# Making the attention tiles of two graph layers in one VectorE pass instead of a ScalarE pass and a VectorE pass

## Chip, core and metric

The kernel runs on one core of one Trainium2 chip. The metric is the device time of one execution in microseconds (us). Engines are named as in the profile: PE is TensorE (matrix products), PEld its weight loads, DVE is VectorE, ACT is ScalarE, POOL is GpSimd, SP is SyncE, which issues nearly all DMAs.

## What is computed

Eight graphs of 1024 nodes with 128 features go through four layers, each followed by a residual sum and a layer norm. Layers 0 and 1 are graph attention with additive scores, layers 2 and 3 are masked dot-product attention with 4 heads. The core of layers 0 (8 heads of 16) and 1 (one head of 128):

```python
e_src = jnp.einsum('bhnf,hf->bhn', x_proj, a_src)
e_dst = jnp.einsum('bhnf,hf->bhn', x_proj, a_dst)
e = jax.nn.leaky_relu(e_src[..., :, None] + e_dst[..., None, :], ALPHA)
beta = jax.nn.softplus(beta_tilde)
e = e + (beta * jnp.log(prior + EPS))[:, None, :, :]
e = jnp.where(adj[None, None, :, :] > 0, e, neg_inf)
attn = jax.nn.softmax(e, axis=-1)
h = jnp.einsum('bhij,bhjf->bhif', attn, x_proj)
```

Layer 1 has the same form without the prior, with ALPHA 0.01 instead of 0.2, and a relu of the result. Layer 2 takes a softmax in each chunk of 128 keys, with scores clipped to ±10; layer 3 over all present keys.

## The kernel before

**Tiles.** exp of a leaky relu of a sum is the larger of two products, each of a row factor and a column factor. After a factor that the softmax divides out, what is left for a pair (j, i) is a maximum of `w_j * rho_i` and a constant `kappa` of the head, times the edge's weight. Columns j (sources) lie on the partitions, rows i (targets) along the free dimension. For layer 0 a tile is 128x1024, one per batch b, group g of four heads, block jt of 128 columns and head q of the group: 8 x 2 x 8 x 4 = 512 tiles. Each takes two steps in a ring of eight buffers. Stage `relu` on ScalarE (L902 to L915) computes relu(w_j * rho - kappa) from the row `rho`, which a DMA has broadcast to all partitions. Stage `mul` on VectorE (L1085 to L1096) adds kappa and multiplies by the edge weights, which are loaded per (b, g, jt) into one of three buffers `edges` (stage `edge`, L753). Stage `gmm` on TensorE (L1353) sums the four tiles of a jt with the values `vp` as weights, and so frees their ring buffers. The values carry a factor `gj`; the column that holds `gj` alone gives the denominator.

Layer 1 makes 8 units per batch in the same ring (stage `l1`, L1245 to L1261), each two blocks of 128x512: two VectorE passes `tensor_scalar` (times w_j, then the maximum with kappa, L1256), and one `scalar_tensor_tensor` (L1260) that multiplies by (absent == 0), read from an 8-bit tile `absent`. Stage `l1mm` (L1405) sums them with the tile as weights.

**Factors.** The row maxima of a batch go into `tops`; stage `tau` (L1171) makes the shift and the row bias `rb8`, `rowx` (L939) the rows and kappa, `nk` (L1186) minus kappa, `dm` (L1190) the column scores less their maximum, `wg` (L947) the exponentials `wj` and `gj`, `vp` (L1200) the values. `rowd` and `rho` (L740, L746) store the rows and load them broadcast, into five row buffers. For layer 1 the same is done by `top1`, `rho1`, `dm1`, `wg1` and `vm1`. Only layer 0 takes its rows through a DMA.

**Layers 2 and 3.** A unit is a block of 128 keys against 512 queries with four heads: scores and mask on TensorE (`sc`, L1454 and L1455), exponentials on ScalarE (`ex`, L1008), in layer 2 the clip on GpSimd (`clip`, L856), sums on TensorE (`den` L1462, `av` L1480 and L1483), reciprocals on ScalarE (`rc`), quotients on VectorE (`mu`, L1301). Layer 3 first needs the maximum of each row: `mx` on TensorE and `mxr` on VectorE (L1284).

**Order.** Nothing is scheduled at run time: each engine, and SyncE's queue of DMAs, runs a list written by a planner at build time (`stages` and `in_turn`). The planner gives each stage a due time, counted in slots of 230 us per batch, and the stages that it waits for. Layer 0 of batch n is due in slot n, layer 1 in slot n + 1, layer 2 in slot n + 2, layer 3 from slot n + 3. It then runs all engines against a table of costs (`WORK`) and landing times, taking on each engine the ready stage with the earliest due time. The result is a pipeline over batches: at the start there is only layer 0, at the end only layers 2 and 3. Once in a list, a stage holds up all behind it on its engine until its inputs are there.

## Time and profile before

| | us |
|---|---|
| median of 3 runs | 2104.61 |
| lowest, highest | 2102.19, 2105.41 |
| profiled execution | 2109.77 |
| its span, first to last instruction | 2108.0 |
| mean granted TensorE clock in the span | 0.937 of full |

The profile comes from one execution; its span leaves out 1.8 us around the instructions. Busy times are the union of an engine's instructions; matmuls are pipelined and overlap, so that their mean durations are longer than their steps. "Idle before" is the time that an engine stood still ahead of a group's instructions, with what ended it. A name with number L1095 is a line of the kernel.

### The profile page before, as it was taken

What the parts mean: (1) busy time and instruction counts of PE and PEld (TensorE: products, weight loads), DVE (VectorE), ACT (ScalarE), POOL (GpSimd) and SP (SyncE); (2) the same over time, 40 slices, a digit from 0 to 9 for tenths busy, and PEclk for the clock granted to TensorE, in tenths of its full rate; (3) what the DMA queues carried; (4) which work ended last, traced back from release to release, by engine and by line L of the source; (5) the groups of instructions that cost most, each with busy time, mean ns of one, the idle gap of its engine ahead of it and who ended that gap; (6) DMA issues with size and microseconds to landing.
All of it is one profiled execution on the core that took longest, in us unless ns stands there. A gap on an engine that the chain in (4) does not pass through costs nothing. (4 is left out here: it accounts for less than half of the span.)

```text
span 2108.0 us, 32535 instructions
## 1 busy us (share of the span) xinstructions
PE 1808.8 (86%) x11384; PEld 716.0 (34%) x11384; DVE 1677.4 (80%) x2835; ACT 1454.3 (69%) x2131; POOL 590.1 (28%) x412
## 2 busy tenths in 40 slices
PE   2466678868999988998899999998999899999787
PEld 1113322523253424343343424342343344323212
DVE  5989888998997899969997899779995884462441
ACT  4876598758769786788669776787668555566224
POOL 6000044512520354015510452015510451361000
PEclk6778899979999999999999999999999999999868
DMA  8554433154315431434224430442231313310200
GB/s 286 204 190 137 130 120 101 41 180 135 100 44 174 130 108 35 150 117 119 91 76 151 135 109 28 142 148 77 96 102 49 100 31 91 85 31 16 80 21 11
DMA packets 144577, 219.89 MB, mean 104 GB/s; under 512 B 9696, under 2 KB 85984, under 8 KB 144416
## 3 DMA queue, kind: packets, MB, share of 16 engines
q1 hardware_dynamic: 143264, 213.62, 32.8%
q10 hardware_dynamic: 1152, 4.19, 0.5%
q8 instruction: 92, 1.51, 0.3%
q14 instruction: 69, 0.57, 0.1%
HBM read 177.61 MB, written 40.11 MB: 103 GB/s over the span
## 5 line engine op out<-in xcount | busy, mean ns | idle before, releaser
L1095 DVE SCALAR_TENSOR_TENSOR ring<-ring,kap,edges 128x1024 f32<-128x1024 f32 x512 | 701.4, 1409 | 107.2 <-ACT ring L914 103.5
L914 ACT ACTIVATE ring<-rho,nkap,wj 128x1024 f32<-128x1024 f32 x512 | 613.4, 1241 | 128.2 <-PE psX L1361 85.0
L1008 ACT ACTIVATE pair<-psX 128x512 f32<-128x512 f32 x1024 | 541.5, 601 | 164.8 <-PE psX L1455 163.9
L856 POOL TENSOR_SCALAR pair<-pair 128x1024 f32<-128x1024 f32 x256 | 324.7, 1278 | 584.6 <-ACT pair L1008 584.5
L1454 PE MATMUL psX<-qs,ks 96*128 96x512 f16 (+1 forms) x1024 | 398.6, 389 | 36.4 <-DMA ks<-parts_d 9.0
L1455 PE MATMUL psX<-absent,identb 128*128 128x512 fp8e4 x1024 | 395.6, 386 | 0.0
L1361 PE MATMUL psX<-ring,vp 128*32 128x512 f32 x2048 | 280.5, 670 | 86.1 <-DVE ring L1095 60.6
L1284 DVE CUSTOM_DVE_ANT_0 psX<-psX,absrow 128x1024 f32<-128x1024 f32 x256 | 308.0, 1242 | 24.5 <-PE psX L1438 23.9
L1483 PE MATMUL psX<-pair,vals 128*32 128x512 f32 x2048 | 272.2, 603 | 4.6 <-DVE mcol L1284 2.4
L866 POOL TENSOR_TENSOR U<-U,chunk 128x512 f32<-128x512 f32 x112 | 174.3, 1556 | 250.3 <-DVE chunk L1301 240.9
L1454 PEld LDWEIGHTS psX<-qs,ks 96*128 96x128 f16 (+1 forms) x1024 | 101.0, 99 | 374.2 <-issue 199.3
L873 POOL TENSOR_TENSOR xb<-xb,bo 128x1024 f32<-128x1024 f32 x16 | 39.0, 2438 | 535.6 <-DMA xb<-xs_d 535.6
L1438 PE MATMUL psX<-ks,qs 96*128 96x512 f16 x512 | 156.9, 412 | 30.2 <-DMA ks<-parts_d 14.9
L1462 PE MATMUL psX<-pair,ones 128*32 128x512 f32 x1024 | 138.6, 612 | 40.7 <-POOL pair L856 36.0
L1020 ACT ACTIVATE den_log<-psX,consts 128x512 f32<-128x512 f32 x128 | 87.7, 685 | 108.8 <-PE psX L1462 108.3
L1361 PEld LDWEIGHTS psX<-ring,vp 128*32 128x32 f32 x2048 | 58.9, 117 | 251.3 <-issue 145.2
L1480 PE MATMUL psX<-pair,ones 128*32 128x512 f32 x1024 | 136.5, 605 | 3.4 <-ACT pair L1008 2.5
L1416 PE MATMUL psX<-U,ring 128*128 128x129 f32 x1024 | 127.6, 279 | 6.5 <-DVE ring L1260 3.6
L1416 PEld LDWEIGHTS psX<-U,ring 128*128 128x128 f32 x1024 | 122.3, 194 | 24.1 <-issue 12.4
L1455 PEld LDWEIGHTS psX<-absent,identb 128*128 128x128 bf16 x1024 | 101.6, 99 | 84.2 <-issue 9.2
L1310 DVE TENSOR_TENSOR U<-psX,rden 128x512 f32<-128x512 f32 x16 | 11.0, 688 | 144.0 <-ACT rden L1027 144.0
L1483 PEld LDWEIGHTS psX<-pair,vals 128*32 128x32 f32 x2048 | 59.1, 110 | 136.7 <-issue 121.8
(125 smaller groups left out, 1698.3 us busy)
## 6 DMA issues: line engine op xcount, KB each, us to landing
edges<-edge_d SPq DMA_DIRECT2D x128, 512.0 KB, 3.7
rho<-rows_d SPq DMA_DIRECT2D x64, 512.0 KB, 5.0
absrow<-absent_d SPq DMA_DIRECT2D x64, 256.0 KB, 2.6
xb<-xs_d SPq DMA_DIRECT2D x32, 512.0 KB, 4.4
parts_d<-hilo SPq DMA_DIRECT2D x32, 512.0 KB, 3.6
xs_d<-xb SPq DMA_DIRECT2D x24, 512.0 KB, 3.5
qs<-parts_d SPq DMA_DIRECT2D x48, 256.0 KB, 4.0
ks<-parts_d SPq DMA_DIRECT2D x48, 256.0 KB, 4.1
```

The source lines that it names most:

```text
L856: nc.gpsimd.tensor_scalar(tile, tile, math.exp(CLIP), math.exp(-CLIP), ALU.min, ALU.max).then_inc(s_clip, 1)
L866: nc.gpsimd.tensor_tensor(part, part, chunk[:, i % 2, :], ALU.add).then_inc(s_ad, 1)
L914: nc.scalar.activation(g_buf(stage), rho_buf(("rho", b, h)), ACT.Relu, bias=nkap[:, b % 2, h:h + 1], scale=wj[:, b % 2, jt, h:h + 1]).then ...
L1008: nc.scalar.activation(pair[:, 2 * (m % 2) + h // 2, (h % 2) * HALF:(h % 2 + 1) * HALF], slot(use), ACT.Exp)\
L1095: nc.vector.scalar_tensor_tensor(tile, tile, kap[:, b % 2, h:h + 1], edges[:, e % EDGES, :], ALU.add, ALU.mult).then_inc(s_mul, 1)
L1284: nc.vector.tensor_tensor_reduce(slot(use), slot(use), absrow[:, a % 2, :], 1.0, LOWEST_MAX, ALU.add, ALU.max, mcol[:, h * NT + it:h * NT ...
L1361: ins = mm(o[q * 32:(q + 1) * 32, i * HALF:(i + 1) * HALF], vp32[g][:, 17 * (4 * jt + q):17 * (4 * jt + q) + 32], g_buf(("relu", b, g, jt, ...
L1416: ins = mm(o[:, i * 2 * P:i * 2 * P + P + 1], tile[:, a * HALF + i * P:a * HALF + (i + 1) * P], vals1[:, j + a, :], start=(j + a == 0 and ...
L1438: ins = mm(o[:, c * HALF:(c + 1) * HALF], qs[3][0:ROWS, h, it * P:(it + 1) * P], ks[3][0:ROWS, h, c * HALF:(c + 1) * HALF], start=True, st ...
L1454: mm(o, ks[l][0:n_rows, h, jt * P:(jt + 1) * P], qs[l][0:n_rows, h, cols], start=True, stop=False)
L1455: mm(o, identb[:, :], absent[:, jt, cols], start=False, stop=True).then_inc(s_xw, 1)
L1483: ins = mm(o[h * 32:(h + 1) * 32, 0:HALF], vals[l][:, jt, h * HD:(h + 1) * HD], pair[:, 2 * m + h // 2, (h % 2) * HALF:(h % 2 + 1) * HALF] ...
```

## The change

The tile is divided by w_j, and w_j moves into the values. A tile of layer 0 becomes max(rho, cj) x edge, one `scalar_tensor_tensor` on VectorE from the row, the column floor cj = kappa / w_j and the edge weights; stage `relu` and its ScalarE pass go, and `mul` takes over its waits (row loaded, `wg` done, ring buffer free). `gj` becomes exp(score - maximum + 40), with the difference held above -120 so that nothing overflows; cj comes from `dc`, made in `dm` with two more instructions. Layer 1 does the same with max(rho1, cj1) x present, two passes of 128x512 per unit; `present` is a new 8-bit tile, made once by eight ScalarE passes (`pres`). kappa and its negative are no longer made. To find the space for `present`, the edge buffers go from three to two, and the rows move into unused partitions of `qs[2]`. The planner's slot is 215 instead of 230, and its costs are changed to match. The diff, without the declarations of tiles and semaphores and with unchanged context cut; lines inside functions stand 12 columns further left than in the file:

```diff
@@ -25,16 +25,18 @@
...
+SHIFT = 40.0
+DST_FLOOR = -120.0
...
-EDGES = 3
+EDGES = 2
 
 X_OF = {0: 0, 5: 0, 1: 1, 3: 1, 2: 2, 4: 2}
-SLOT = 230.0
+SLOT = 215.0
@@ -43,10 +45,10 @@
...
-    "act": dict(relu=1.14, gev=0.92, gev1=0.5, htc=0.92, rowc=1.0, rowx=1.15, wg=0.26, rs=0.48, xtc=0.92, rho1=1.12, wg1=0.22,
+    "act": dict(pres=1.1, gev=0.92, gev1=0.5, htc=0.92, rowc=1.0, rowx=1.15, wg=0.26, rs=0.48, xtc=0.92, rho1=1.12, wg1=0.22,
...
-    "dve": dict(mul=1.27, hn=1.0, xadd=1.12, xadd1=1.26, stat=2.25, gam=4.34, norm=2.15, top=1.4, tau=1.28, nk=0.08, dm=0.1,
-    vp=0.7, top1=1.3, dm1=0.08, vm1=0.65, l1=2.4, lo=1.2, vb=1.13, mxr=1.17, mu=0.62, absn=0.6, abs8=0.65, edm=1.2, lw=3.0),
+    "dve": dict(mul=1.25, hn=1.0, xadd=1.12, xadd1=1.26, stat=2.25, gam=4.34, norm=2.15, top=1.4, tau=1.28, dm=0.4,
+    vp=0.7, top1=1.3, dm1=0.25, vm1=0.65, l1=1.35, lo=1.2, vb=1.13, mxr=1.17, mu=0.62, absn=0.6, abs8=0.65, edm=1.2, lw=3.0),
@@ -81,8 +83,8 @@
...
-        self.tiles += [(("relu", n, g, jt, q), ("gmm", n, g, jt)) for jt in range(NT) for q in range(4)]
-        self.row_uses += [(("rho", n, 4 * g + q), ("relu", n, g, NT - 1, q)) for q in range(4)]
+        self.tiles += [(("mul", n, g, jt, q), ("gmm", n, g, jt)) for jt in range(NT) for q in range(4)]
+        self.row_uses += [(("rho", n, 4 * g + q), ("mul", n, g, NT - 1, q)) for q in range(4)]
@@ -250,15 +252,14 @@
...
-        step(t + 14.0, ("rowx", b), ("tau", b), ("rowc", b), when(b >= 2, "mul", b - 2, 1, NT - 1, 3))
-        step(t + 15.0, ("nk", b), ("rowx", b))
+        step(t + 14.0, ("rowx", b), ("tau", b), ("rowc", b))
...
 step(t + 1.5, ("wg", b, g), ("dm", b, g), ("vp", b, 0) if g else when(b, "vp", b - 1, 1),
-     when(b >= 2, "relu", b - 2, g, NT - 1, 3))
+     when(b >= 2, "mul", b - 2, g, NT - 1, 3))
@@ -268,12 +269,10 @@
...
     for q in range(4):
-        stage = ("relu", b, g, jt, q)
+        stage = ("mul", b, g, jt, q)
         older = (jt, q - 1) if q else (jt - 1, 3)
-        step(t + 3.0 * q, stage, ("rho", b, 4 * g + q), ("nk", b), ("wg", b, g), seq.tile_freed_by(stage),
-             when(older > (0, -1), "relu", b, g, *older))
-        step(t + 3.0 * q + 1.5, ("mul", b, g, jt, q), stage, ("edge", b, g, jt),
-             when(older > (0, -1), "mul", b, g, *older))
+        step(t + 3.0 * q + 1.5, stage, ("rho", b, 4 * g + q), ("wg", b, g), ("edge", b, g, jt),
+             seq.tile_freed_by(stage), when(older > (0, -1), "mul", b, g, *older))
@@ -353,6 +352,7 @@
...
+        step(100.0 + 10.0 * it, ("pres", it), ("abs8", it))
@@ -515,6 +515,7 @@
...
+        present = sb("present", [P, NT, N], F8)
@@ -533,7 +534,7 @@
...
-        rows = sb("rows", [8, N])
+        rows = qs[2][ROWS:ROWS + 8, 0:2, :].rearrange("p a n -> p (a n)").bitcast(F32)
@@ -898,21 +895,11 @@
...
-    elif name == "relu":
-        b, g, jt, q = key
-        h = 4 * g + q
-        if jt == 0:
-            act.wait_ge(*row_loaded(b, h))
-            if q == 0:
-                act.wait_ge(s_nk, b + 1)
-                act.wait_ge(s_wg, nth["wg", b, g])
-        user = seq.tile_freed_by(stage)
-        if user[0] == "eds":
-            act.wait_ge(s_adjT[user[1]], 32)
-        else:
-            act.wait_ge(s_gmm, sums_use[user])
-        nc.scalar.activation(g_buf(stage), rho_buf(("rho", b, h)), ACT.Relu,
-                             bias=nkap[:, b % 2, h:h + 1], scale=wj[:, b % 2, jt, h:h + 1]).then_inc(s_relu, 1)
+    elif name == "pres":
+        t, = key
+        act.wait_ge(s_abs8, t + 1)
+        nc.scalar.activation(present[:, t, :], absent[:, t, :], ACT.Identity, bias=ones[:, 0:1], saturate=False)\
+            .then_inc(s_pres, 1)
@@ -935,22 +922,21 @@
...
     elif name == "rowx":
         b, = key
         act.wait_ge(s_rb8, b + 1)
         act.wait_ge(*freed(("tops", b)))
-        if b >= 2:
-            act.wait_ge(s_mul, nth["mul", b - 2, 1, NT - 1, 3])
-        nc.scalar.activation(kap[:, b % 2, :], tau[:, b % 2, :], ACT.Exp, scale=-1.0).then_inc(s_kap, 1)
-        nc.scalar.activation(rows[:, :], rows[:, :], ACT.Exp, bias=rb8[:, :], scale=LAM[0]).then_inc(s_rows, 1)
+        nc.scalar.activation(rows, rows, ACT.Exp, bias=rb8[ROWS:ROWS + 8, :], scale=LAM[0]).then_inc(s_rows, 1)
     elif name == "wg":
         b, g = key
         act.wait_ge(s_dm, nth["dm", b, g])
         if b or g:
             act.wait_ge(*freed(("val", b, 0) if g else ("val", b - 1, 1)))
-        nc.scalar.activation(wj[:, b % 2, :, 4 * g:4 * g + 4], dm[:, :, :], ACT.Exp, scale=LAM[0])
-        nc.scalar.activation(gj[:, :, :], dm[:, :, :], ACT.Exp, scale=SLOPE[0]).then_inc(s_wg, 1)
+        if b >= 2:
+            act.wait_ge(s_mul, nth["mul", b - 2, g, NT - 1, 3])
+        nc.scalar.activation(cj[:, b % 2, :, 4 * g:4 * g + 4], dc[:, :, :], ACT.Exp)
+        nc.scalar.activation(gj[:, :, :], dm[:, :, :], ACT.Exp, bias=consts[:, 2:3]).then_inc(s_wg, 1)
@@ -970,17 +956,17 @@
...
-        nc.scalar.activation(kap1[:, :], tau1[:, :], ACT.Exp, scale=-1.0).then_inc(s_kap1, 1)
         nc.scalar.activation(rho_buf(stage), slot(("bc", b, 1)), ACT.Exp, bias=rb1[:, :], scale=LAM[1])\
             .then_inc(free_sem(("bc", b, 1)), 1)
     elif name == "wg1":
         b, half = key
         act.wait_ge(s_dm1, 2 * b + half + 1)
+        act.wait_ge(s_rb1, b + 1)
         cols = slice(4 * half, 4 * half + 4)
         if b and half == 0:
             act.wait_ge(s_gmm, sums_use["l1mm", b - 1, 7])
-        nc.scalar.activation(wj1[:, cols], dm1[:, cols], ACT.Exp, scale=LAM[1])
-        nc.scalar.activation(gj1[:, cols], dm1[:, cols], ACT.Exp, scale=SLOPE[1]).then_inc(s_wg1, 1)
+        nc.scalar.activation(cj1[:, cols], dm1[:, cols], ACT.Exp, bias=ntau1[:, :], scale=-LAM[1])
+        nc.scalar.activation(gj1[:, cols], dm1[:, cols], ACT.Exp, bias=consts[:, 2:3]).then_inc(s_wg1, 1)
@@ -1088,12 +1074,17 @@
         e = edge_no[b, g, jt]
         if q == 0:
             dve.wait_ge(s_edge[e % EDGES], 16 * (e // EDGES + 1))
-            if jt == 0:
-                dve.wait_ge(s_kap, b + 1)
-        tile = g_buf(("relu", *key))
-        dve.wait_ge(s_relu, nth["relu", b, g, jt, q])
-        nc.vector.scalar_tensor_tensor(tile, tile, kap[:, b % 2, h:h + 1], edges[:, e % EDGES, :],
-                                       ALU.add, ALU.mult).then_inc(s_mul, 1)
+        if jt == 0:
+            dve.wait_ge(*row_loaded(b, h))
+            if q == 0:
+                dve.wait_ge(s_wg, nth["wg", b, g])
+        user = seq.tile_freed_by(stage)
+        if user[0] == "eds":
+            dve.wait_ge(s_adjT[user[1]], 32)
+        else:
+            dve.wait_ge(s_gmm, sums_use[user])
+        nc.vector.scalar_tensor_tensor(g_buf(stage), rho_buf(("rho", b, h)), cj[:, b % 2, jt, h:h + 1],
+                                       edges[:, e % EDGES, :], ALU.max, ALU.mult).then_inc(s_mul, 1)
     elif name == "hn":
         b, g = key
         use = ("ut", b, g)
@@ -1176,17 +1167,14 @@
...
-        link(nc.vector.tensor_tensor(tau[:, i, :], tops[:, i, 0:8], tops[:, i, 8:16], ALU.add))
-        link(nc.vector.tensor_scalar(tau[:, i, :], tau[:, i, :], LAM[0], -TAU_START, ALU.mult, ALU.add))
-        link(nc.vector.tensor_scalar(tau[:, i, :], tau[:, i, :], 0.0, None, ALU.max))
-        link(nc.vector.scalar_tensor_tensor(rbias[:, :], tops[:, i, 8:16], LAM[0], tau[:, i, :],
-                                            ALU.mult, ALU.subtract))
-        link(nc.vector.tensor_tensor(rbias[0:8, :], rbias[0:8, :], identf[0:8, 0:8], ALU.mult))
-        nc.vector.tensor_reduce(rb8[:, :], rbias[0:8, :], AX.X, ALU.add).then_inc(s_rb8, 1)
-    elif name == "nk":
-        b, = key
-        dve.wait_ge(s_kap, b + 1)
-        nc.vector.tensor_scalar(nkap[:, b % 2, :], kap[:, b % 2, :], -1.0, None, ALU.mult).then_inc(s_nk, 1)
+        link(nc.vector.tensor_tensor(ntau[:, i, :], tops[:, i, 0:8], tops[:, i, 8:16], ALU.add))
+        link(nc.vector.tensor_scalar(ntau[:, i, :], ntau[:, i, :], -LAM[0], TAU_START - SHIFT, ALU.mult, ALU.add))
+        link(nc.vector.tensor_scalar(ntau[:, i, :], ntau[:, i, :], -SHIFT, None, ALU.min))
+        link(nc.vector.scalar_tensor_tensor(rbias[:, :], tops[:, i, 8:16], LAM[0], ntau[:, i, :],
+                                            ALU.mult, ALU.add))
+        r8 = slice(ROWS, ROWS + 8)
+        link(nc.vector.tensor_tensor(rbias[r8, :], rbias[r8, :], identf[r8, r8], ALU.mult))
+        nc.vector.tensor_reduce(rb8[r8, :], rbias[r8, :], AX.X, ALU.add).then_inc(s_rb8, 1)

@@ -1194,9 +1182,14 @@
...
-        nc.vector.tensor_tensor(dm[:, :, :], l3d(slot(use))[:, :, 64:68],
-                                tops[:, b % 2, 8 + 4 * g:12 + 4 * g].unsqueeze(1).broadcast_to([P, NT, 4]),
-                                ALU.subtract).then_inc(s_dm, 1)
+        dve.wait_ge(s_rb8, b + 1)
+        link(nc.vector.tensor_tensor(dm[:, :, :], l3d(slot(use))[:, :, 64:68],
+                                     tops[:, b % 2, 8 + 4 * g:12 + 4 * g].unsqueeze(1).broadcast_to([P, NT, 4]),
+                                     ALU.subtract))
+        link(nc.vector.tensor_scalar(dm[:, :, :], dm[:, :, :], DST_FLOOR, None, ALU.max))
+        nc.vector.scalar_tensor_tensor(dc[:, :, :], dm[:, :, :], -LAM[0],
+                                       ntau[:, b % 2, 4 * g:4 * g + 4].unsqueeze(1).broadcast_to([P, NT, 4]),
+                                       ALU.mult, ALU.add).then_inc(s_dm, 1)

@@ -1219,18 +1212,20 @@
...
-            link(nc.vector.tensor_tensor(tau1[:, :], top1[:, 0:1], top1[:, 1:2], ALU.add))
-            link(nc.vector.tensor_scalar(tau1[:, :], tau1[:, :], LAM[1], -TAU_START, ALU.mult, ALU.add))
-            link(nc.vector.tensor_scalar(tau1[:, :], tau1[:, :], 0.0, None, ALU.max))
-            nc.vector.scalar_tensor_tensor(rb1[:, :], top1[:, 0:1], LAM[1], tau1[:, :], ALU.mult, ALU.subtract)\
+            link(nc.vector.tensor_tensor(ntau1[:, :], top1[:, 0:1], top1[:, 1:2], ALU.add))
+            link(nc.vector.tensor_scalar(ntau1[:, :], ntau1[:, :], -LAM[1], TAU_START - SHIFT, ALU.mult, ALU.add))
+            link(nc.vector.tensor_scalar(ntau1[:, :], ntau1[:, :], -SHIFT, None, ALU.min))
+            nc.vector.scalar_tensor_tensor(rb1[:, :], top1[:, 0:1], LAM[1], ntau1[:, :], ALU.mult, ALU.add)\
-        nc.vector.tensor_tensor(dm1[:, 4 * half:4 * half + 4].unsqueeze(2), v[:, :, P:P + 1],
-                                top1[:, 0:1].unsqueeze(1).broadcast_to([P, 4, 1]), ALU.subtract).then_inc(s_dm1, 1)
+        d1 = dm1[:, 4 * half:4 * half + 4]
+        link(nc.vector.tensor_tensor(d1.unsqueeze(2), v[:, :, P:P + 1],
+                                     top1[:, 0:1].unsqueeze(1).broadcast_to([P, 4, 1]), ALU.subtract))
+        nc.vector.tensor_scalar(d1, d1, DST_FLOOR, None, ALU.max).then_inc(s_dm1, 1)

@@ -1249,16 +1244,13 @@
         cols = slice(half * HALF, (half + 1) * HALF)
         if u == 0:
             dve.wait_ge(*freed(("bc", b, 1)))
-            dve.wait_ge(s_kap1, b + 1)
             dve.wait_ge(s_wg1, 2 * b + 2)
+            dve.wait_ge(s_pres, NT)
         dve.wait_ge(s_gmm, sums_use[seq.tile_freed_by(stage)])
         for i in range(2):
-            ins = nc.vector.tensor_scalar(tile[:, i * HALF:(i + 1) * HALF], rho_buf(("rho1", b))[:, cols],
-                                          wj1[:, j + i:j + i + 1], kap1[:, :], ALU.mult, ALU.max)
-        link(ins)
-        t2 = tile.rearrange("p (a n) -> p a n", a=2)
-        nc.vector.scalar_tensor_tensor(t2, absent[:, j:j + 2, cols], 0.0, t2, ALU.is_equal, ALU.mult)\
-            .then_inc(s_l1, 1)
+            ins = nc.vector.scalar_tensor_tensor(tile[:, i * HALF:(i + 1) * HALF], rho_buf(("rho1", b))[:, cols],
+                                                 cj1[:, j + i:j + i + 1], present[:, j + i, cols], ALU.max, ALU.mult)
+        ins.then_inc(s_l1, 1)
     elif name == "lo":
         l, b, m = key
         use = (("q", "k")[m], l, b)
@@ -1359,7 +1351,7 @@
...
-                         g_buf(("relu", b, g, jt, q))[:, i * HALF:(i + 1) * HALF],
+                         g_buf(("mul", b, g, jt, q))[:, i * HALF:(i + 1) * HALF],

```

## Rows read from the trace of the kernel before

**Rows 1.** The page: span, and busy time of each engine

```profile
span 2108.0 us, 32535 instructions
...
PE 1808.8 (86%) x11384; PEld 716.0 (34%) x11384; DVE 1677.4 (80%) x2835; ACT 1454.3 (69%) x2131; POOL 590.1 (28%) x412
```

**Rows 2.** Windows: busy of PE, PEld, DVE, ACT, POOL; PEclk, DMA, GB/s; last L1095 alone

```profile
0.00:600.00 600.00, 422.05 (x2549) 176.54 (x2550) 529.09 (x757) 429.89 (x526) 175.64 (x115) 0.85 0.44 143
600.00:1616.00 1016.00, 947.61 (x6238) 380.87 (x6241) 902.71 (x1524) 781.53 (x1156) 294.03 (x199) 0.99 0.35 107
1616.00:2108.00 492.00, 439.12 (x2603) 158.60 (x2595) 245.60 (x555) 242.85 (x451) 120.44 (x99) 0.93 0.18 51
...
600.00:1616.00 1016.00, 404.71 (x287) 0.99 0.35 107
```

**Rows 3.** Waits of PE, 0 to 600 us, then 600 to 1616: total, times, longest

```profile
PE psX L1361 <- DVE ring L1095: 50.7, 25, 5.0
...
PE psX L1462 <- POOL pair L856: 17.0, 19, 1.9
PE psX L1361 <- DVE ring L1095: 9.9, 11, 1.9
```

**Rows 4.** The chain that ended last, its last 130 us: start, us, what

```profile
1984.09 4.58 DMA ks<-parts_d
...
1995.87 1.12 DVE psX L1284
...
2028.63 1.81 DMA qs<-mrow
...
2091.09 1.07 PE psX L1480 x8
2095.38 2.53 PE psX L1496 x16
```

**Rows 5.** Groups by line: busy, mean ns, idle before and its releaser

```profile
L1095 DVE SCALAR_TENSOR_TENSOR ring<-ring,kap,edges 128x1024 f32<-128x1024 f32 x512 | 701.4, 1409 | 107.2 <-ACT ring L914 103.5 <-DMA edges<-edge_d 3.0
L914 ACT ACTIVATE ring<-rho,nkap,wj 128x1024 f32<-128x1024 f32 x512 | 613.4, 1241 | 128.2 <-PE psX L1361 85.0 <-PE psX L1416 41.0 <-DMA rho<-rows_d 2.1
...
L1260 DVE SCALAR_TENSOR_TENSOR ring<-absent,ring 128x1024 f32<-128x1024 fp8e4 x64 | 87.9, 1374 | 2.2
...
L1256 DVE TENSOR_SCALAR ring<-rho,wj,kap 128x512 f32<-128x512 f32 x128 | 86.3, 715 | 2.4 <-PE psX L1361 2.4
```

**Rows 6.** Durations of single lines, ns, min/median/max; first L1095 from 50 to 150; L1260 also by stage

```profile
L1095 DVE SCALAR_TENSOR_TENSOR ring<-ring,kap,edges x68: 1275/1280/1286, 51.1 to 147.6; 128x1024 f32<-128x1024 f32 x68
...
L1095 DVE SCALAR_TENSOR_TENSOR ring<-ring,kap,edges x512: 1252/1279/3406, 51.1 to 1616.1; 128x1024 f32<-128x1024 f32 x171
...
L914 ACT ACTIVATE ring<-rho,nkap,wj x512: 1220/1232/1342, 49.7 to 1614.8; 128x1024 f32<-128x1024 f32 x171
...
L1256 DVE TENSOR_SCALAR ring<-rho,wj,kap x128: 531/541/1502, 199.8 to 1727.0; 128x512 f32<-128x512 f32 x128
...
L1260 DVE SCALAR_TENSOR_TENSOR ring<-absent,ring x64: 1224/1226/2172, 200.8 to 1728.5; 128x1024 f32<-128x1024 fp8e4 x64
...
L1260 DVE SCALAR_TENSOR_TENSOR ring<-absent,ring x23: 1224/1226/1941, 200.8 to 597.1; 128x1024 f32<-128x1024 fp8e4 x23
...
L1260 DVE SCALAR_TENSOR_TENSOR ring<-absent,ring x33: 1224/1226/2172, 602.1 to 1538.8; 128x1024 f32<-128x1024 fp8e4 x33
...
L1301 DVE TENSOR_TENSOR chunk<-psX,rden x112: 656/684/693, 291.9 to 1911.2; 128x512 f32<-128x512 f32 x112
```

**Rows 7.** GpSimd's clip: its line, and beside tiles in the timeline

```profile
L856 POOL TENSOR_SCALAR pair<-pair x256: 1029/1040/2816, 258.2 to 1904.7; 128x1024 f32<-128x1024 f32 x128
...
1010.90 4.99 POOL L856 TENSOR_SCALAR pair<-pair 128x1024 f32<-128x1024 f32 x3
...
1011.03 3.96 DVE L1095 SCALAR_TENSOR_TENSOR ring<-ring,kap,edges 128x1024 f32<-128x1024 f32 x2
```

**Rows 8.** Waits of DVE and ACT, whole span; the third from 0 to 600 us

```profile
DVE ring L1095 <- ACT ring L914: 103.5, 66, 5.9
...
ACT ring L914 <- PE psX L1361: 85.0, 53, 5.3
ACT ring L914 <- PE psX L1416: 41.0, 41, 2.3
...
DVE ring L1095 <- ACT ring L914: 15.8, 11, 5.9
DVE ring L1095 <- DMA edges<-edge_d: 3.0, 1, 3.0
```

**Rows 9.** Small steps: linked instructions in the timeline, and three lines

```profile
1113.00 0.17 DVE L1179 TENSOR_TENSOR tau<-tops 128x8 f32<-128x8 f32 x1
1113.20 0.17 DVE L1180 TENSOR_SCALAR tau<-tau 128x8 f32<-128x8 f32 x1
...
L945 ACT ACTIVATE kap<-tau x8: 192/204/241, 22.6 to 1342.8; 128x8 f32<-128x8 f32 x8
...
L966 ACT ACTIVATE xT<-psX x24: 1001/1010/1027, 169.3 to 1967.5; 128x1024 f32<-128x1024 f32 x24
...
L1189 DVE TENSOR_SCALAR nkap<-kap x8: 152/152/401, 23.9 to 1344.4; 128x8 f32<-128x8 f32 x8
```

**Rows 10.** Tiles back to back; edge and row loads, the second and third before 100 us

```profile
122.20 9.66 DVE L1095 SCALAR_TENSOR_TENSOR ring<-ring,kap,edges 128x1024 f32<-128x1024 f32 x8
...
edges<-edge_d SPq DMA_DIRECT2D x11, 512.0 KB, 5.2
rho<-rows_d SPq DMA_DIRECT2D x9, 512.0 KB, 6.8
...
DMA to landing us min/median/max: 3.1/3.7/9.3
...
DMA to landing us min/median/max: 3.3/5.0/9.4
...
rho<-rows_d SPq DMA_DIRECT2D x64, 512.0 KB, 5.0
```

40 lines of the change are left out of this document (18 added, 22 removed).

## The prediction, made before the changed kernel was run

> **What bounds the kernel now.** I read the busy shares first: TensorE 86% of the span, VectorE 80%, ScalarE 69% [rows 1]. No engine is full, so the span has to be cut into stages. The windows [rows 2] show three. Up to 600 us VectorE works 529 us of 600 and TensorE 422, at a granted clock of 0.85: the layers 0 and 1 of the first batches cost much VectorE and little TensorE, and layers 2 and 3, which fill TensorE, can't start yet. From 600 to 1616 us (the last layer 0 tile) TensorE is busy 948 of 1016 us and VectorE 903. From 1616 to the end VectorE is half idle and TensorE works 439 of 492 us. So the end is set by how soon VectorE hands TensorE its work in the first stage, and by TensorE itself afterwards. TensorE stands idle 178 us in the first stage, 68 in the second, 53 in the third (the window less the busy time). In the waits [rows 3] it stood 50.7 us in the first stage for layer 0 tiles, in the second 17.0 for GpSimd's clip and 9.9 for tiles: many small waits, none that is large. The last 110 us are the last batch's layer 3 alone; the chain [rows 4] goes through its parts' DMAs, the maxima and the units, none of which is edited.
>
> **Layer 0 tiles.** 512 relu passes of ScalarE go, 613.4 us of its 1454 [rows 5]. The 512 VectorE passes stay, one for one, same operation kind, same size, both tensors in SBUF. What does one cost? Mean 1409 ns, but median 1279 and longest 3406 [rows 5, 6]. From 50 to 150 us, with ScalarE's relus running beside them and GpSimd's first clip still to come at 258 us, 68 of them lie between 1275 and 1286 ns [rows 6, 7]. Where GpSimd's clip runs beside, two took 3.96 us together and three clips 4.99, against a clip's median of 1.04 [rows 7]. So it is GpSimd that stretches them, not ScalarE; taking the relus off ScalarE makes no tile cheaper. I cost the 512 passes at no change (if ScalarE were behind the stretch, 512 x 0.13 = 67 us of VectorE would come free; the 68 passes speak against it). The Trainium skill, "SBUF — State Buffer", section on which engines contend, has the same rule: a VectorE instruction with two SBUF inputs shares a port pair with a GpSimd instruction that reads SBUF, and ScalarE has ports of its own. By that rule too the stretch of the tiles stays.
>
> What goes on VectorE's side is the wait for the relu: 103.5 us in 66 waits, 15.8 us in 11 waits of the first stage [rows 8]. A tile used to need buffer free, relu (median 1.232 us [rows 6]), product; now buffer free, product. Each wait is shorter by the relu, so of 15.8 us some 11 x 1.23 = 13 us go in the first stage, and some 68 of the 103.5 in the rest. But ScalarE's own waits for the buffers, 85.0 + 41.0 us behind the sums of layers 0 and 1 [rows 8], pass to VectorE, where the maxima, quotients and norms of layers 2 and 3 now queue behind a tile that waits. The relu's length is a cushion that nearly covers them: 94 waits x 1.23 = 116 us of 126.
>
> **Layer 1 tiles.** 64 units. Before, two clamp passes 128x512 and one mask pass 128x1024: (86.3 + 87.9) / 64 = 2.72 us per unit [rows 5]; undisturbed 2 x 0.541 + 1.226 = 2.31 [rows 6], so 0.41 is stretch over three instructions. After, two passes of 128x512 with two SBUF inputs. No such row exists; half of the 1.226 is 0.613 (an end), the 128x512 product of two tensors takes 0.684 [rows 6], and I take that as it has the same number of elements and its own fixed part. Two make 1.37, plus two thirds of the stretch, 0.28: 1.65. Gain 1.08 us per unit; ends 0.94 (all the stretch stays) and 1.49 (half the mask pass each, no stretch). Of the units 23 lie before 600 us, 33 in the second stage, 8 in the third. First stage 23 x 1.08 = 25 us of VectorE, second 36.
>
> Here the rows speak against part of the change: the clamp pass took 0.541 us for 512 elements, the mask pass 1.226 for 1024 [rows 6], so the passes that go are the cheap ones. Whoever priced by elements (2048 before, 1024 after) would halve 2.72, expect 1.36 per unit and 31 us in the first stage instead of 25. The Trainium skill, "VectorE: DVE Perf Modes", section on mode 2x_2P, says that a float32 tensor-scalar instruction within SBUF can use both read ports and one with two tensors can't. By that rule too it is the dear kind that stays; it says a factor of two, of which the trace shows only a part, and the sum by the rule would lose another few us in the first stage.
>
> **Small steps.** dm gets two more linked instructions in 16 places, dm1 one more in 16, nk (8) goes: 40 more. Linked small instructions follow each other every 0.20 us [rows 9]: 8 us of VectorE, 3 of it in the first stage. ScalarE loses 16 exponentials of about 0.21 us [rows 9] and gains eight `present` passes of 128x1024; ScalarE's pass of that size takes 1.01 to 1.23 [rows 6, 9], so 8 to 10 us, due when the relus of the first stage would have kept it busy: hidden in the 77 us that one batch's 64 relus leave (613.4 / 8). If that cover were gone, layer 1 of batch 0 (first tile 200 us) would wait. The added waits (dm for rb8, wg for the tiles of two batches earlier, wg1 for rb1) are for things done earlier on the same queue: nothing. The rows' move into spare partitions of qs costs nothing.
>
> **Buffers.** Edge buffers go from three to two. A load may start when the tiles two before are made, and must land during four passes: eight passes in a row took 9.66 us, so 4.83 for four [rows 10]. The loads land in 3.7 us (median), 5.2 in the first 100 us, 9.3 at most [rows 10], with 3.0 us of stall in all so far [rows 8]. So where tiles are made back to back the loads just miss: 5.2 + 0.32 to issue is 0.7 over, and that holds for some dozen loads; later 12 us lie between loads (16 per some 196 us of a batch, 1565 us over 8), which covers them. I take 5 us; ends 0 and 12 loads x (9.3 + 0.32 - 4.83) = 57. The row buffers come free after the product instead of the relu: later by a pass or so, with landings of 5.0 us median, 6.8 in the first 100 [rows 10]: 3 us. SyncE's queue holds the other loads behind an edge load that waits; I see none that is late by that.
>
> **The sum.** First stage: 25 + 13 - 3 - 5 - 3 = 27 us. There VectorE is the bound, and every us that it saves TensorE's work starts earlier. Second stage: VectorE has 36 us less to do and loses most of its wait, ScalarE loses 287 of the 512 relus (356 us of its 782 [rows 2, 5]) and answers at once when scores are ready, which also feeds the clip. TensorE's own work doesn't shrink, so only its 68 us of idle time can go; I take half, 34. Ends: 0 and 68. Third: 2. Together 63. The planner's tables and the slot of 215 instead of 230 reorder every queue; no row shows what that brings, and it is part of why the range is wide. The profiled execution took 2109.77, 5.2 above the median of the three runs: 2109.8 - 63 = 2047, by the median's scale 2041.6, say 2041.
>
> **The rivals.** (1) TensorE is already the bound after 600 us, its small waits come from the order of its queue, and only the first stage pays: 27 + 2 = 29 us, 2076. For it: 93% busy; against: the stage's idle time has names (clip, tiles) that hang on ScalarE and VectorE. Chance 0.18. (2) More comes: the second stage's idle time goes whole and the first stage's wait for tiles (50.7) too: 68 + 51 = 119, 1986. Chance 0.09. (3) Slower: the two edge buffers. SyncE issues in a written order, with loads and stores of layers 2 and 3 between the edge loads, and an edge load that comes late now stops VectorE, with everything behind the tile. The mechanism decides when the mean stall over 128 loads passes 63 / 128 = 0.5 us; at 0.8 us it costs 102 and gives 2105 + 39 = 2144. For it: landings up to 9.3 and a cover cut from 9.66 to 4.83; against: one stall of 3.0 us so far. Chance 0.08. (4) No change: the cushion fails, VectorE takes over ScalarE's 126 us of waits for buffers whole, 22 more than the 103.5 it loses, which with the other costs eats the first stage's gain: about 2105. It is also where it would land if the reordered queues ate the gain. Chance 0.05. That the change doesn't do what it says would show as ScalarE still making 512 passes; nothing speaks for it.
>
> **How the numbers follow.** The forecast has 0.60 and spans 2000 to 2070 by its own ends. The range has to take in rival 1, whose ends reach 2090, and most of rival 2: 1992 to 2092 leaves out rivals 3 and 4 and the edge of 2, under 2 in 10. Below 2100.4 (0.2% less, about what a measurement of this kernel tells from no change) lie the forecast and rivals 1 and 2: 0.87; within 0.2% rival 4: 0.05; slower rival 3: 0.08.
>
> **What would show it.** ScalarE's busy time at 840 to 860 us, VectorE's at 1600 to 1620, tiles' median still 1.28 and mean near 1.41; layer 1 units at 1.65; the last layer 0 tile by 1560 us instead of 1616; TensorE's busy share near 89% with its busy time as before or, from a higher clock in the first stage, a little less. Wrong: VectorE waiting for DMA edges over 30 us (rival 3), VectorE waiting for TensorE's sums over 60 us (rival 4), the last tile early and yet the end hardly moved (rival 1).

## The result, and the profile after

The changed kernel takes 2080.36 us (median of 4 runs, 2077.35 to 2084.39), the kernel before 2105.01 beside it: ratio 0.9887, 95% interval 0.9864 to 0.9910, so 24 us less. The forecast was 63 us less, 2041. The profiled execution took 2077.69 us; its span went from 2108.0 to 2075.9 us. All ratios below are to the kernel before on the same chip; a difference of 0.01 between two ratios is 21 us.

The page's busy line and the windows of the three stages, as [rows 1, 2]:

```profile
span 2075.9 us, 32002 instructions
...
PE 1802.4 (87%) x11384; PEld 713.4 (34%) x11384; DVE 1630.8 (79%) x2811; ACT 899.5 (43%) x1611; POOL 588.5 (28%) x413
```

```profile
0.00:600.00 600.00, 429.37 (x2577) 179.91 (x2577) 526.30 (x760) 185.80 (x303) 181.75 (x116) 0.86 0.44 142
600.00:1616.00 1016.00, 957.69 (x6354) 384.34 (x6351) 873.07 (x1526) 483.99 (x883) 292.64 (x202) 1.00 0.36 110
1616.00:2076.00 460.00, 415.38 (x2459) 149.11 (x2457) 231.42 (x527) 229.70 (x427) 114.07 (x96) 0.93 0.18 50
```

ScalarE works 900 us instead of 1454, VectorE 1631 instead of 1677, TensorE as much as before. ScalarE's busy time falls by 555 us, not by the relus' 613 (the prediction had asked for 840 to 860): the busy times of groups that overlap are counted once in an engine's sum. TensorE's idle time in the first stage went only from 178 to 171 us, in the second from 68 to 58. The last layer 0 tile starts at 1590 us, 26 us earlier than before; the prediction had asked for 1560. The groups of the two tile lines, as [rows 5], and layer 1's line by itself, as [rows 6]:

```profile
L1086 DVE SCALAR_TENSOR_TENSOR ring<-rho,cj,edges 128x1024 f32<-128x1024 f32 x512 | 698.0, 1409 | 119.0 <-PE psX L1353 58.7
...
L1251 DVE SCALAR_TENSOR_TENSOR ring<-rho,cj,present 128x512 f32<-128x512 f32 x128 | 121.2, 999 | 0.0
```

```profile
L1251 DVE SCALAR_TENSOR_TENSOR ring<-rho,cj,present x128: 732/740/1769, 199.4 to 1687.1; 128x512 f32<-128x512 f32 x128
```

The layer 0 tile costs the same 1409 ns as before. A layer 1 unit costs 121.2 / 64 = 1.89 us, against 2.72 before. And VectorE's idle time ahead of the layer 0 tiles did not fall: 119.0 us, 107.2 before. What it waited for ahead of them (total us, times; before, the list was led by the relu, [rows 8]):

```profile
  PE psX L1353: 58.7, 22
  DMA edges<-edge_d: 50.6, 9
  PE psX L1408: 8.4, 5
```

The wait for the relu is gone; in its place stand 58.7 + 8.4 us for the sums of layers 0 and 1, by which TensorE frees the ring buffers, and 50.6 us for edge loads, which had been 3.0. Both pass the marks that the prediction had set as signs of its rivals 3 and 4 (edges over 30 us, sums over 60). Five of the nine edge stalls, 35.5 us, lie after 600 us, where I had expected none. One of them in the timeline of SyncE's queue, then of VectorE (start, us, engine, line; the bracket is idle time before):

```profile
1098.79 0.38 SPq L807 DMA_DIRECT2D parts_d<-hilo  x1
1105.78 1.26 SPq L815 DMA_DIRECT2D ks<-parts_d  x3
1107.09 0.91 SPq L757 DMA_DIRECT2D edges<-edge_d  x2
```

```profile
1102.65 1.28 DVE L1086 SCALAR_TENSOR_TENSOR ring<-rho,cj,edges 128x1024 f32<-128x1024 f32 x1
1112.37 3.67 DVE L1086 SCALAR_TENSOR_TENSOR ring<-rho,cj,edges 128x1024 f32<-128x1024 f32 x3 [8.44 <-DMA edges<-edge_d]
```

SyncE stores q/k parts at 1098.8 and waits for the store to land (6.9 us after its issue), since the loads of `ks` right behind it read what it wrote. Those go out at 1105.8, and only then, at 1107.1, the edge loads that stand behind them. The last tile before it had been made by 1103.9; VectorE stands still 8.44 us. This comes back once per batch: the five stalls after 600 us end at 655, 883, 1112, 1340 and 1565 us, each behind the same store.

Where the time came from can be read off the first layer 3 maximum and the first one of the sixth batch (line of the maxima, min/median/max ns, then first and last start in us; second row of each kernel from 1540 to 1700 us):

```profile
L1284 DVE CUSTOM_DVE_ANT_0 psX<-psX,absrow x256: 1212/1233/1269, 492.3 to 2026.5; 128x1024 f32<-128x1024 f32 x128
...
L1284 DVE CUSTOM_DVE_ANT_0 psX<-psX,absrow x20: 1217/1233/1267, 1657.5 to 1699.0; 128x1024 f32<-128x1024 f32 x20
```

```profile
L1276 DVE CUSTOM_DVE_ANT_0 psX<-psX,absrow x256: 1205/1224/1267, 485.2 to 1994.4; 128x1024 f32<-128x1024 f32 x128
...
L1276 DVE CUSTOM_DVE_ANT_0 psX<-psX,absrow x30: 1205/1221/1265, 1625.2 to 1694.7; 128x1024 f32<-128x1024 f32 x30
```

The first stage gave 492.3 - 485.2 = 7 us, the five batches between (1165.2 against 1140.0, so 233 and 228 us each) 25 us, what follows nothing: from 1657.5 and 1625.2 the last maxima are 369 us away in both. The same two stretches by engine (busy time of PE, PEld, DVE, ACT, POOL), first before, then after:

```profile
0.00:492.00 492.00, 325.35 (x1958) 139.31 (x1962) 424.78 (x615) 352.57 (x412) 124.31 (x75) 0.83 0.47 156
492.00:1657.00 1165.00, 1082.36 (x7071) 436.18 (x7062) 1031.40 (x1729) 880.46 (x1306) 355.36 (x246) 0.99 0.35 105
```

```profile
0.00:485.00 485.00, 325.19 (x1918) 138.22 (x1922) 415.57 (x601) 133.88 (x209) 123.98 (x76) 0.84 0.48 156
485.00:1625.00 1140.00, 1070.87 (x7079) 431.61 (x7071) 991.14 (x1710) 541.10 (x984) 352.53 (x244) 1.00 0.35 108
```

In the first, VectorE has 9 us less work and 2 us more idle time; in the second 40 us less work and 15 us more idle time (134 before, 149 after). The wait that was to go has grown. The two profiled executions lie 32 us apart, 8 more than the medians, so a stage's share is good to some us only.

### The profile page after: what moved, and what is told of

It reads as the page before. It is cut to its first block and busy times, and to the rows that moved or that the text cites. A ratio compares the mean times of both kernels' runs of the same rounds, so it can differ in the third digit from the quotient of the medians.

```text
span 2075.9 us, 32002 instructions
## 1 busy us (share of the span) xinstructions
PE 1802.4 (87%) x11384; PEld 713.4 (34%) x11384; DVE 1630.8 (79%) x2811; ACT 899.5 (43%) x1611; POOL 588.5 (28%) x413
## 5 line engine op out<-in xcount | busy, mean ns | idle before, releaser
L1086 DVE SCALAR_TENSOR_TENSOR ring<-rho,cj,edges 128x1024 f32<-128x1024 f32 x512 | 698.0, 1409 | 119.0 <-PE psX L1353 58.7
L1454 PE MATMUL psX<-pair,ones 128*32 128x512 f32 x1024 | 139.1, 617 | 17.9 <-POOL pair L853 10.5
L1251 DVE SCALAR_TENSOR_TENSOR ring<-rho,cj,present 128x512 f32<-128x512 f32 x128 | 121.2, 999 | 0.0
L1293 DVE TENSOR_TENSOR chunk<-psX,rden 128x512 f32<-128x512 f32 x112 | 76.2, 681 | 31.7 <-issue 19.2
```

Of the source, the lines that this page charges most:

```text
L1086: nc.vector.scalar_tensor_tensor(g_buf(stage), rho_buf(("rho", b, h)), cj[:, b % 2, jt, h:h + 1], edges[:, e % EDGES, :], ALU.max, ALU.mul ...
```

## The experiments

Every run is of the whole program, with 4 to 12 runs of its own against 11 to 23 of the kernel before.

**Price of each engine's time.** Work added or put back, most of it with the lists of the changed kernel as they are.

The layer 1 passes of two batches made twice:

```diff
+for i in range(2) if b in (0, 1) else ():      # the other kernel: (3, 4)
+    ins = nc.vector.scalar_tensor_tensor(...)  # the same pass
+if b in (0, 1):
+    link(ins)
 for i in range(2):
```

> The changed kernel with the layer 1 passes of batches 0 and 1 made twice (16 units, same values): 16 x (2 x 0.74 us) = 24 us more of VectorE, all of it before layer 3 of batch 0 starts. Theory V, VectorE bounds the first stage, each of its us is one of the end: 15 to 27 us later, 2096 to 2108. Theory S, the first stage has slack (waits, order): under 8 us, 2080 to 2088.

> The same doubling for batches 3 and 4, in the stage in which TensorE is busy 94%: the same 24 us of VectorE. Theory T, TensorE alone bounds that stage: under 6 us, 2080 to 2086. Theory C, VectorE and TensorE hold each other up in their written order there: 10 us and more.

Measured 2107.12 (ratio 0.9990, 0.9978 to 1.0002) and 2110.70 (1.0009, 0.9992 to 1.0026): 22 and 26 us more than the change alone (0.9887), and VectorE's busy time grew by 22 and 26 us. Theories V and C hold: with the lists as they are, work added to VectorE comes out at the end one for one, in the second stage too, where TensorE is busy 94%. The first maximum came at 509.8 in the first kernel, 25 us late; in the second at 486.3, with the delay in the batches after.

Layer 1 in three passes again, lists unchanged, and the same with 2.4 us per unit in the table:

```diff
+ins = nc.vector.tensor_scalar(tile[...], rho_buf(...)[:, cols], cj1[...], None, ALU.max)   # twice
+ins = nc.vector.scalar_tensor_tensor(t2, absent[:, j:j + 2, cols], 0.0, t2, ALU.is_equal, ALU.mult)
-    "dve": dict(... l1=1.35 ...)               # second kernel alone
+    "dve": dict(... l1=2.4 ...)
```

> The changed kernel with layer 1 in three passes again (maximum, maximum, mask from the tile of absent edges); all lists stay as planned for two passes. VectorE's busy time rises by 64 x 0.8 = 53 us at most. If VectorE's passes gave much of the gain: 2095 or more. If ScalarE's relief gave it alone, as the run with its load put back suggests: 2080 to 2088.

> The changed kernel with layer 1 in three passes, as before, but with 2.4 us per unit in the planner's table, so that all lists are made for it. It took 2134 with lists made for 1.35. Theory L, work that the lists don't know costs one for one and known work less: 2095 to 2115. Theory D, VectorE's work costs one for one in any list: 2128 to 2140.

Measured 2134.39 (1.0123, 1.0104 to 1.0142) and 2103.74 (0.9972, 0.9961 to 0.9983). Its unit took 2.72 us:

```profile
L1255 DVE SCALAR_TENSOR_TENSOR ring<-absent,ring 128x1024 f32<-128x1024 fp8e4 x64 | 90.5, 1414 | 2.2
L1251 DVE TENSOR_SCALAR ring<-rho,cj 128x512 f32<-128x512 f32 x128 | 83.7, 695 | 0.0
...
L1251 DVE TENSOR_SCALAR ring<-rho,cj x128: 470/481/1506, 198.3 to 1736.7; 128x512 f32<-128x512 f32 x128
```

(90.5 + 83.7) / 64. So 53 us of VectorE cost 50 us when the lists don't know them, and 18 when they do (0.9972 against 0.9887). Removing the third pass is worth those 18 us, 15 if the changed kernel too has 2.4 in its table (0.9903, below); the other 32 are what lists made for 1.35 cost. The one-for-one price thus holds for work that the lists don't know: the first maximum of the planned kernel came at 489.8 us, 5 us late, although VectorE had worked 16 us more by then.

512 ScalarE passes put back, for which nobody waits, once without and once with the planner's knowledge. They read and write 8-bit tiles and take 1.05 us, not the relu's 1.24, so ScalarE's busy time comes back only to 1371 and 1375 us, not to 1454:

```diff
+elif name == "relu":
+    ...
+    nc.scalar.activation(spare[:, n % 2, :], absent[:, 0, :], ACT.Relu, saturate=False).then_inc(s_relu, 1)
```

> The changed kernel with 512 ScalarE passes of 128x1024 put back that nobody waits for, into a spare tile, at the places in ScalarE's list at which the planner starts the tiles; all other lists stay. ScalarE's busy time returns to some 1450 us. Theory A, the relief of ScalarE gave the second stage's gain (exponentials in time for TensorE): 2095 to 2110. Theory B, ScalarE had slack enough and VectorE's lost work and lost waits are the gain: 2078 to 2088.

> The changed kernel with 512 ScalarE passes that nobody waits for, as in the run that put them back, but planned: they stand in the table at 1.14 us with the relu's own inputs. That run took 2116 with lists that did not know them. Theory L: 2085 to 2100. If ScalarE's load itself costs the time: 2110 to 2120.

Measured 2116.14 (1.0046, 1.0027 to 1.0066) and 2103.14 (0.9975, 0.9962 to 0.9987). The relief of ScalarE counts: 33 us against lists made without the load, 19 us against lists made with it. The first lies above theory A's 2110, the second between the two ranges given for it. It lies in the second stage; the first maximum came at 482 us with the load, 485 without. From 600 to 1500 us, unplanned load (first row) and changed kernel (second):

```profile
600.00:1500.00 900.00, 826.10 (x5347) 328.23 (x5346) 753.60 (x1316) 631.83 (x988) 264.79 (x176) 0.99 0.36 108
```

```profile
600.00:1500.00 900.00, 846.26 (x5589) 336.92 (x5585) 792.61 (x1364) 429.29 (x781) 278.54 (x193) 1.00 0.37 112
```

TensorE does 826 us of work with the load and 846 without, in the same 900.

**The slot and the costs.**

```diff
-SLOT = 215.0
+SLOT = 230.0                     # slot230; before_slot215 is the kernel before with 215
-mul=1.25 ... l1=1.35
+mul=1.4 ... l1=1.85              # costs_measured
```

> The changed kernel with the planner's slot back at 230. If the shorter slot is what gave (or took) time, it moves by over 5 us; if the gain is the work that VectorE and ScalarE lost, it stays within 5 us of 2080.

> The kernel of before with a slot of 215 alone. If the reordering were the gain, it comes to 2080 to 2090; if the removed passes are, it stays at 2100 to 2110.

> The changed kernel with two costs in the planner's table at their measured means: a layer 0 tile 1.40 instead of 1.25, a layer 1 unit 1.85 instead of 1.35. Nothing but the order in the lists changes. If the lists' error costs time: 2050 to 2072. If not: within 6 us of 2080.

Measured 2084.80 (0.9905, 0.9879 to 0.9932), 2100.03 (0.9972, 0.9955 to 0.9988) and 2088.55 (0.9895, 0.9877 to 0.9913). The slot gave the kernel before 6 us; in the changed kernel neither it nor better costs can be told from the change itself, whose interval they overlap. The third fell into neither of its ranges. Costs nearer to the measured ones are not of themselves better lists.

**The buffer, and the halves.** The changed kernel with a third edge buffer, and the kernel before with two.

```diff
-EDGES = 2
+EDGES = 3                        # edges3: logarithms in place, three bias vectors left out for the space
-EDGES = 3
+EDGES = 2                        # before_edges2
```

> The changed kernel with a third edge buffer again. The space comes from the logarithm of the denominators, which is made in place, and from three bias vectors (layer 3's value and output bias, layer 2's beta) that are left out, so that the output lacks them; the instructions stay as many. Theory A, the missing edge buffer took the first stage's gain: VectorE's waits for edges (50.6 us in 9 waits in the changed kernel, 15.1 of it before 600 us) fall under 10 us and the time falls by 10 to 20 us, to 2060 to 2070. Theory B, TensorE's work sets the pace from the first scores on and the stalls fall into slack: within 5 us of 2080.

> The kernel of before with two edge buffers instead of three, planned so. Theory E, the missing buffer costs in either scheme and is what the layer 0 half gives back: 2120 or more. Theory N, it costs little, as the third buffer gave the changed kernel only 3 us: 2103 to 2113.

Measured 2077.16 (0.9873, 0.9845 to 0.9902) and 2115.04 (1.0041, 1.0025 to 1.0056). The kernel before loses 9 us with two buffers, between the two ranges given. The changed one wins 3 with three, which its interval doesn't separate from nothing. That looks like theory B: the stalls for edges are gone, the waits for sums rose from 58.7 to 73.4 us, and though all idle time ahead of the tiles fell from 119.0 to 80.9 us, the end moved by 3. So idle time of VectorE does not count one for one at the end, as the doubled work did.

```profile
DVE ring L1084 <- PE psX L1351: 73.4, 30, 4.3
```

Then the halves alone. Layer 1's half on the kernel before, with two buffers and 1.35 in the table; with 2.4 in the table; with 1.35 and three buffers. Layer 0 keeps its `relu` and `mul`; `top1`, `dm1`, `wg1`, `l1` and `pres` are as changed, and so is the slot of 215.

```diff
-l1=1.35
+l1=2.4                           # l1_only_planned
-EDGES = 2
+EDGES = 3                        # l1_only_edges3, with l1=1.35, three bias vectors left out
```

> The kernel of before with the layer 1 half of the change alone: two passes per unit with the present tile, factors of layer 1 as changed, two edge buffers, slot 215; layer 0 keeps its relu on ScalarE and its product on VectorE. Theory D, a us of VectorE is a us of the end at this point and layer 0's half costs time: 2045 to 2065, faster than the whole change. Theory R, ScalarE's relief is needed for the gain: 2080 or more.

> The layer 1 half alone (layer 0 as before, two edge buffers, slot 215) with 2.4 us per unit in the planner's table instead of 1.35; it took 2156 with 1.35, of measured 1.9. Theory L, the table's error in layer 1 made it slow: 2075 to 2100. Theory E, the missing buffer with the relu in the path did: 2140 to 2160.

> The layer 1 half alone with a third edge buffer (three bias vectors left out for the space, so the output lacks them), 1.35 us per unit in the table. Theory E: 2060 to 2100. Theory L: 2140 or more.

Measured 2156.45 (1.0230, 1.0210 to 1.0250), 2093.00 (0.9927, 0.9912 to 0.9941), 2117.67 (1.0052, 1.0034 to 1.0069). My expectation for the first failed by 90 us: less work and a slower kernel. One number in the table is worth 64 us there, the buffer 37 with 1.35 in the table; 2117.67 lies in neither of its ranges. The 2.4 is no nearer to the measured unit (1.81 us in that kernel) than 1.35, and gives the better lists. With it, layer 1's half gains 24 us on its nearest partner, the kernel before with two buffers (1.0041 to 0.9927). That partner has the slot of 230, and the shorter slot alone gave the kernel before 6 us, so up to 6 of the 24 can be the slot's.

Layer 0's half alone, with three buffers and the table at 2.4:

```diff
-EDGES = 2
+EDGES = 3
-present = sb("present", [P, NT, N], F8)        # and the pres stage; layer 1 in three passes
```

> The layer 0 half alone: no relu on ScalarE, layer 1 in three passes from the tile of absent edges, no present tile, three edge buffers, 2.4 us per unit in the table. With two buffers and the present passes it took 2104. Theory E, the buffer is what the layer 0 half paid: 2080 to 2092. Theory W, VectorE's own waits for the sums replace those for the relu and eat ScalarE's relief, buffer or not: 2098 to 2108.

Measured 2082.65 (0.9886, 0.9865 to 0.9907): layer 0's half, with three buffers and the slot of 215, gives the whole gain of the change (against the kernel before with that slot, 0.9972, it is 18 us). Its partner with two buffers was the three-pass kernel of above, 0.9972: 18 us for the buffer and the eight present passes. The groups of both, first with two, then with three buffers:

```profile
L1086 DVE SCALAR_TENSOR_TENSOR ring<-rho,cj,edges 128x1024 f32<-128x1024 f32 x512 | 694.5, 1404 | 109.0 <-PE psX L1356 64.3 <-DMA edges<-edge_d 41.9 <-DMA rho<-rows_d 1.4
```

```profile
L1083 DVE SCALAR_TENSOR_TENSOR ring<-rho,cj,edges 128x1024 f32<-128x1024 f32 x512 | 696.7, 1407 | 83.0 <-PE psX L1352 73.3 <-DMA edges<-edge_d 8.7 <-DMA rho<-rows_d 0.7
```

Edge stalls 41.9 against 8.7 us; the waits for sums grew by 9.

**Both halves with buffer and table.** Last, the change itself with 2.4 in the table, and the same with a third buffer:

```diff
-ones = sb("ones", [P, P])
+ones = sb("ones", [P, HD])                     # its column broadcast as weights for tbc
-bvB = {l: sb(f"bv{l}", [P, P]) for l in (2, 3)}
+bvB = {l: sb(f"bv{l}", [P, P], F16) for l in (2, 3)}
-mrow = sb("mrow", [32, P], F16)
+mrow = qs[2][ROWS:P, 2, 0:P]
...
+EDGES = 3                                      # full3_planned; den_log and lnvs in place, betac in mvs[3]
```

> The changed kernel with 2.4 us per layer 1 unit in the planner's table instead of 1.35 (1.9 measured); only the lists differ. Theory L, the table's error costs in the whole change as in its layer 1 half (63 us there): 2050 to 2070. Theory S, in the whole change there is slack for it: within 8 us of 2080, as with the costs at their measured means (2088).

> The whole change with a third edge buffer and 2.4 us per layer 1 unit in the table. The space for the buffer comes from small tiles: logarithms made in place, a value of 1 broadcast for a weight load, two value biases held in float16, the row of maxima in unused partitions. If the halves add once both have buffer and table (layer 0's half 2083 with three buffers, layer 1's 22 to 24): 2055 to 2065. If the bound is now TensorE and the tiles' waits for it, and only one half can be cashed: 2074 to 2083.

Measured 2088.09 (0.9903, 0.9882 to 0.9925) and **2063.54 (0.9788, 0.9767 to 0.9809)**. In the first, theory L fails: 2.4 in the table gives the whole change nothing with two buffers. In the second the halves add: layer 0's half with three buffers 0.9886, less layer 1's (0.0085 to 0.0114), makes 0.977 to 0.980. This kernel leaves nothing out and beats both, the kernel before by 45 us and the change by 21.

```profile
span 2061.7 us, 32004 instructions
...
PE 1800.7 (87%) x11384; PEld 714.8 (35%) x11384; DVE 1639.4 (80%) x2813; ACT 903.1 (44%) x1611; POOL 585.5 (28%) x413
```

```profile
L1087 DVE SCALAR_TENSOR_TENSOR ring<-rho,cj,edges 128x1024 f32<-128x1024 f32 x512 | 695.8, 1407 | 83.7 <-PE psX L1354 73.0 <-DMA edges<-edge_d 10.1 <-DMA rho<-rows_d 0.5
```

Its first maximum came at 483 us, the one of the sixth batch at 1611 (before: 492 and 1657), so 226 us per batch. Between the two:

```profile
483.00:1611.00 1128.00, 1075.96 (x7077) 433.94 (x7069) 993.93 (x1713) 543.83 (x985) 345.07 (x243) 0.99 0.35 108
```

VectorE is idle 134 us there, as long as before the change and 15 us less than in the changed kernel: now its smaller work comes out whole.

**GpSimd's share.** GpSimd's clip on 8 columns of 1024, which leaves out the clip of the other scores:

```diff
-nc.gpsimd.tensor_scalar(tile, tile, math.exp(CLIP), math.exp(-CLIP), ALU.min, ALU.max)
+nc.gpsimd.tensor_scalar(tile[:, 0:8], tile[:, 0:8], math.exp(CLIP), math.exp(-CLIP), ALU.min, ALU.max)
```

> The changed kernel with GpSimd's clip made on 8 of 1024 columns, so that it leaves out the clip of the other scores. It takes away the stretch of VectorE's two-input passes (68 us in layer 0, 33 us in layer 1) and the wait for the clip. If the coupling of GpSimd, VectorE and TensorE is what keeps the second stage above TensorE's own work: 30 to 60 us less, 2020 to 2050. If TensorE's own work bounds it: 2065 to 2078.

Measured 2000.80 (0.9485, 0.9470 to 0.9499), 85 us less than the change by the ratios, more than either theory gave it. Busy line, then the window from 600 to 1500 us:

```profile
PE 1786.4 (90%) x11384; PEld 711.9 (36%) x11384; DVE 1557.9 (78%) x2811; ACT 897.1 (45%) x1611; POOL 362.6 (18%) x413
```

```profile
600.00:1500.00 900.00, 882.93 (x5910) 355.98 (x5906) 791.80 (x1394) 445.51 (x816) 173.77 (x197) 1.00 0.38 118
```

And the group of its layer 0 tiles:

```profile
L1086 DVE SCALAR_TENSOR_TENSOR ring<-rho,cj,edges 128x1024 f32<-128x1024 f32 x512 | 663.2, 1341 | 117.8 <-PE psX L1353 60.3 <-DMA edges<-edge_d 46.9 <-PE psX L1408 9.0
```

VectorE's busy time fell by 73 us although none of its instructions changed, and TensorE is busy 98% in that window, against 94%. The edit also shortens the clip itself, from 1.04 to 0.20 us, and with it TensorE's waits for it, from 10.5 to 0.8 us; how the 85 us divide between the two was not tested. There TensorE's own work is the bound, at some 217 us per batch (first maximum 460.7, sixth batch 1547.2).

## Why the prediction was wrong

The direction and the place of most of the gain held. The size didn't (63 us forecast, 24 measured), nor did the reading that TensorE itself sets the end after 600 us. The stages' gains below are those of the profiled executions. By the steps:

- **Layer 0 tiles cost the same.** Right: 1409 ns before and after, median 1279 and 1277. ScalarE's relus had not stretched them; with GpSimd's clip cut short the mean fell to 1341. The Trainium skill, "SBUF — State Buffer", section "Who interferes with whom", puts such stretch down to a port pair that VectorE and GpSimd share; the run agrees.
- **"VectorE loses most of its wait."** This is the step that failed, with the term for the buffers below. I took the relu's length as a cushion that would cover the waits for ring buffers and wrote off most of the 103.5 us, 13 of them in the sum for the first stage. Idle time ahead of the tiles rose instead, from 107.2 to 119.0 us: 67 us for sums and 50.6 for edges. Of the 49 us by which VectorE's work shrank up to the sixth batch's first maximum, 17 went into more idle time, and 32 were left to gain. In no kernel with layer 0's half did the idle time ahead of the tiles fall under 79 us, so the cushion covered a small part of what I had counted on it. I had also named the price, under rival 4 (22 us more than the wait that goes), and given it 0.05.
- **Two edge buffers, 5 us.** Too small, and for the wrong reason. I compared landing time with four passes, and that margin holds in the median (landing 3.5 us). Six of the nine stalls, 39.5 of the 50.6 us, come from SyncE's written order: an edge load stands behind a store that must land first (the five after 600 us, and one of 4.0 us that ends at 253). The other three, 11 us in the first stage, I did not trace. That was rival 3's mechanism, priced as if it needed 0.5 us per load to matter; it came to (50.6 - 3.0) / 128 = 0.37. The buffer is worth 9 us before the change and 3 in the changed kernel with its own table, which its interval doesn't separate from nothing; with 2.4 in the table it is worth 18 under layer 0's half (the `present` passes included) and 24 in the whole.
- **Layer 1 unit 1.65 us.** It took 1.89, and 1.98 and 1.95 in the two kernels with 2.4 in the table. The undisturbed pass is 0.740 us, not the 0.684 of a product that reads PSUM and has no operand per partition, and two passes met as much stretch as three had: 121.2 - 128 x 0.740 = 26 us, as 0.41 x 64 before. My own lower end for the gain (0.94 per unit) was nearer than my pick, and 0.83 lies below it.
- **First stage 27 us.** 7 came. I counted 23 units up to 600 us, but the stage that matters ends with the first maximum at 492, with 16 units: 16 x 0.83 = 13 us, and 13 for the relu waits, less 15.1 for edges and 8.4 for sums, is 3, less 3 for the small steps: nothing, where 7 came. The windows say how: 9 us less work, 2 us more idle time. The assumption under it, a us of VectorE for a us of the end, holds for the doubled passes, which the lists don't know (22 us for 22); with three passes planned, 16 us of VectorE moved the first maximum by 5.
- **Second stage 34 us.** 25 came, for both reasons given. ScalarE's relief (19 us planned) and layer 1's passes (15 to 24, the slot's part in it) are both real; the 15 us more of idle time took back most of one of them. I had taken half of TensorE's 68 idle us without a row for the half; between the two maxima its idle time went from 83 to 69 us.
- **Reordering.** "No row shows what that brings" was true, and it deserved a rival of its own: one number of the table moved the layer 1 half by 64 us. The 2.4 of before stood nearer to the measured 2.72 than the new 1.35 to 1.89.
- **Rival 1** gave nearly the right number (2076) by luck: it let only the first stage pay, 27 us, and 7 came there. TensorE was not the bound after 600 us; VectorE's doubled passes and the short clip both say so. Its other half, that the order of the lists costs time, the runs bear out.

What stays open: why the third buffer gives 3 us with the table at 1.35 and 24 at 2.4, and why the table's 2.4 helps with three buffers (0.9873 to 0.9788) and not with two. Some of each list's quality may be chance; I have no run that separates it. What is left of the forecast in the best kernel (63 against 45 us) I put down to the 73 us of waits for sums, and that is argued, not shown. The slot gave 6 us in the kernel before and nothing clear in the changed one; no run has a half or the best kernel with the slot of 230.

## What to carry to other kernels

When a pass goes from a helper engine and its waits move to an engine that is nearly full, count the waits there as they stand, not as gone, and ask for every buffer that is given up what stands ahead of its refill in the DMA queue, not how long the refill takes. In a kernel whose orders are written from a table of costs, change the table and the code in separate runs: here layer 1's half with a new cost in the table was 48 us slower than the kernel before, and the same code with the old cost 15 us faster, both with one buffer fewer. Two halves that give 24 and 21 us (0.9886, then 0.9788) can hide behind one buffer; testing them apart showed it.
